# Gate and up of the first FFN: Strassen's seven block products for chunk pairs 2 to 4

### What is the reference?

```python
def _layernorm(x, axis=-1, eps=1e-05):
    m = jnp.mean(x, axis=axis, keepdims=True)
    v = jnp.var(x, axis=axis, keepdims=True)
    return (x - m) / jnp.sqrt(v + eps)
...
    def _L0_ffn_ref(x, ln_w, gate_w, up_w, down_w):
        var = jnp.mean(jnp.square(x), axis=-1, keepdims=True)
        nx = x * jax.lax.rsqrt(var + RMS_EPS) * ln_w
        g = jnp.einsum('bsh,ih->bsi', nx, gate_w)
        u = jnp.einsum('bsh,ih->bsi', nx, up_w)
        return jnp.einsum('bsi,hi->bsh', jax.nn.silu(g) * u, down_w)
    x = L0_attn_hidden_states
    x = x + 0.5 * _L0_ffn_ref(_layernorm(x, axis=-1), ...)
    x = x + _L0_attn_ref(_layernorm(x, axis=-1), ...)
    x = x + 0.5 * _L0_ffn_ref(_layernorm(x, axis=-1), ...)
```

### Which lines change?

The 2x2 block form takes as one operand two chunks by two halves of the 512 input columns, and as the other the two halves of the input columns by early and late 256 tokens. For chunk pairs 2, 3 and 4 (chunks 4 to 9) it replaces eight block products, for gate and for up, by seven (Winograd's variant of Strassen). VectorE makes four sums of the weights for each pair in the float32 raw buffers, and once four sums of the tokens, for which GpSimd first adds the tokens' high and low parts. All sums are split into high and low parts. Three partial results share a gate or up pair of banks; ScalarE copies some of them to SBUF and VectorE adds them. TensorE's down tiles of the pair before are placed between the products. The low parts of chunks 5, 7 and 9 and of down panels 3 and 4 move to VectorE, and the panel order changes. The core of the diff (left out: buffers, semaphores and the waits of the panel loads):

```diff
+WINO = [2, 3, 4]
+WINO_CHUNKS = [2 * p + e for p in WINO for e in range(2)]
+PLAIN = [c for c in range(NC) if c not in WINO_CHUNKS]
+MIX = [("g", 1), ("u", 1), ("g", 6), ("u", 6), ("g", 7), ("u", 7), ("g", 5), ("u", 5), ("g", 2), ("u", 2),
+       ("g", 4), ("u", 4), ("g", 3), ("u", 3)]
+
+
 FFN1_START = [("gu", 0), ("gu", 1), ("gu", 2), ("d", 0)]
-FFN1_STEP = [([("gu", c + 3)] if c + 3 < NC else []) + ([("d", (c + 1) // 2)] if c % 2 and c < NC - 1 else [])
-             for c in range(NC)]
-for step, panel in zip(range(6, 13), [("k", 0), ("q", 0, 0), ("q", 0, 1), ("v", 0), ("o", 0, 0), ("o", 0, 1)]):
-    FFN1_STEP[step].append(panel)
+FFN1_STEP = {0: [("gu", 3)], 1: [("d", 1), ("gu", 4)], 3: [("gu", 5)], 4: [("d", 2), ("gu", 6), ("gu", 7)],
+             6: [("gu", 8), ("gu", 9), ("d", 3)], 8: [("d", 4), ("gu", 10), ("gu", 11), ("gu", 12), ("k", 0)],
+             10: [("d", 5), ("gu", 13), ("q", 0, 0)], 11: [("d", 6), ("q", 0, 1)], 12: [("v", 0), ("o", 0, 0)],
+             13: [("o", 0, 1)]}
...
-LOW_ON_DVE = ({("gu", 1), ("d", 0)} | {("o", g, 1) for g in range(1, NG - 2)} |
+LOW_ON_DVE = ({("gu", 1), ("d", 0)} | {("gu", 2 * p + 1) for p in WINO} | {("d", 3), ("d", 4)} | {("o", g, 1) for g in range(1, NG - 2)} |
...
+            def whole(n, out):
+                tokens = slice(2 * P * n, 2 * P * (n + 1))
+                pool.wait_ge(n_hi_done, rows_to(2 * n + 1))
+                pool.wait_ge(n_lo_done, rows_to(2 * n + 1))
+                pool.tensor_tensor(out[:, :, :], f(n_hi[:, :, tokens]), f(n_lo[:, :, tokens]), ALU.add).then_inc(n_full, 1)
+
+            def s12_low(pair):
+                b = WINO.index(pair) % 2
+                pool.wait_ge(sums_high_done, made_before(pair, 2) + 1)
+                pool.tensor_tensor(s12_lo[b][:, :, :, :, :], s12[:, :, :, :, :], f(s12_hi[b][:, :, :, :, :]),
+                                   ALU.subtract).then_inc(s12_low_done, 1)
+
+            whole(0, n_early)
+            low(("gu", 2))
+            whole(1, n_late)
+            for c in range(NC):
+                for panel in FFN1_STEP.get(c, []):
+                    if panel == ("gu", 2 * WINO[1]):
+                        pool.wait_ge(t_low_done, 2)
                     low(panel)
+                if c == 3:
+                    s12_low(WINO[0])
+                elif c // 2 + 1 in WINO[1:] and c % 2 == 0:
+                    s12_low(c // 2 + 1)
             rstd_of(QT, 1)
...
+            def sums_high(pair, which):
+                b = WINO.index(pair) % 2
+                if WINO.index(pair) >= 2:
+                    act.wait_ge(mixed_done, made_before(pair - 1, len(MIX)))
+                act.wait_ge(sums_done, made_before(pair, 4) + (2, 4)[which])
+                if which == 0:
+                    act.copy(s12_hi[b][:, :, :, :, :], s12[:, :, :, :, :]).then_inc(sums_high_done, 1)
+                else:
+                    act.copy(s4_hi[b][:, :, :, :], s4[:, :, :, :]).then_inc(sums_high_done, 1)
+
+            def tokens_high():
+                for n in range(2):
+                    act.wait_ge(tokens_mixed, 2 * n + 2)
+                    act.copy(t_hi[:, 2 * n:2 * n + 2, :, :], t_full[:, 2 * n:2 * n + 2, :, :]).then_inc(t_high_done, 1)
+
+            def mix_unit(pair, panels):
+                following = pair + 1 if pair + 1 in WINO else None
+
+                act.wait_ge(mixed_done, mixed(pair, "g", 1))
+                act.copy(mix_y("g"), mix_x("g")).then_inc(mix_copied, 1)
+                act.wait_ge(mixed_done, mixed(pair, "u", 1))
+                act.wait_ge(h_done, 2 * pair)
+                act.copy(mix_y("u"), mix_x("u")).then_inc(mix_copied, 1)
+                high(panels[0])
+                act.wait_ge(mixed_done, mixed(pair, "g", 6))
+                act.copy(silu_pair[:, 1, EARLY], mix_y("g")).then_inc(mix_copied, 1)
+                act.wait_ge(mixed_done, mixed(pair, "u", 6))
+                act.copy(up_late[:, EARLY], mix_y("u")).then_inc(mix_copied, 1)
+                act.wait_ge(mixed_done, mixed(pair, "g", 7))
+                act.copy(silu_pair[:, 1, LATE], mix_z("g")).then_inc(mix_copied, 1)
+                act.wait_ge(mixed_done, mixed(pair, "u", 7))
+                act.copy(up_late[:, LATE], mix_z("u")).then_inc(mix_copied, 1)
+                high(panels[1])
+                if following:
+                    sums_high(following, 0)
+                    if panels[2][0] == "gu":
+                        high(panels[2])
+                    sums_high(following, 1)
+                else:
+                    high(panels[2])
+                act.wait_ge(mixed_done, mixed(pair, "g", 4))
+                act.activation(silu_pair[:, 0, EARLY], mix_x("g"), ACT.Silu).then_inc(mix_silu_done, 1)
+                act.wait_ge(mixed_done, mixed(pair, "g", 3))
+                act.activation(silu_pair[:, 0, LATE], mix_y("g"), ACT.Silu).then_inc(mix_silu_done, 1)
+                act.wait_ge(mix_added, made_before(pair, 4) + 3)
+                act.activation(silu_pair[:, 1, :], silu_pair[:, 1, :], ACT.Silu).then_inc(mix_silu_done, 1)
+                for c in (2 * pair, 2 * pair + 1):
+                    act.wait_ge(h_done, c + 1)
+                    act.copy(h_hi[c % HELD][:, :], hf[c % 2][:, :]).then_inc(h_hi_done, 1)
+                for panel in panels[2 if following and panels[2][0] != "gu" else 3:]:
+                    high(panel)
...
+            def sums(pair):
+                first, second = (raw[NUMBER["gu", 2 * pair + e] % RING][:, :].rearrange("p (m k n) -> p m k n", m=2, k=KT)
+                                 for e in range(2))
+                done = made_before(pair, 4)
+                dve.wait_ge(raw_in[NUMBER["gu", 2 * pair] % RING], 16 * (NUMBER["gu", 2 * pair] // RING + 1))
+                dve.wait_ge(raw_in[NUMBER["gu", 2 * pair + 1] % RING], 16 * (NUMBER["gu", 2 * pair + 1] // RING + 1))
+                if WINO.index(pair):
+                    dve.wait_ge(s12_low_done, WINO.index(pair))
+                dve.tensor_tensor(s12[:, 0, :, :, :], second[:, :, 0:2, :], second[:, :, 2:, :],
+                                  ALU.add).then_inc(sums_done, 1)
+                dve.wait_ge(sums_done, done + 1)
+                dve.tensor_tensor(s12[:, 1, :, :, :], s12[:, 0, :, :, :], first[:, :, 0:2, :],
+                                  ALU.subtract).then_inc(sums_done, 1)
+                dve.tensor_tensor(second[:, :, 0:2, :], first[:, :, 0:2, :], second[:, :, 0:2, :],
+                                  ALU.subtract).then_inc(sums_done, 1)
+                dve.wait_ge(sums_done, done + 2)
+                dve.tensor_tensor(s4[:, :, :, :], first[:, :, 2:, :], s12[:, 1, :, :, :],
+                                  ALU.subtract).then_inc(sums_done, 1)
+
+            def s4_low(pair):
+                b = WINO.index(pair) % 2
+                dve.wait_ge(sums_high_done, made_before(pair, 2) + 2)
+                dve.tensor_tensor(s4_lo[b][:, :, :, :], s4[:, :, :, :], f(s4_hi[b][:, :, :, :]),
+                                  ALU.subtract).then_inc(s4_low_done, 1)
+
+            def mix_tokens():
+                b11, b21 = n_early[:, 0:2, :], n_early[:, 2:, :]
+                b12, b22 = n_late[:, 0:2, :], n_late[:, 2:, :]
+                t1, t2, t3, t4 = (t_full[:, n, :, :] for n in range(4))
+                dve.wait_ge(n_full, 2)
+                dve.tensor_tensor(t1, b12, b11, ALU.subtract).then_inc(tokens_mixed, 1)
+                dve.wait_ge(tokens_mixed, 1)
+                dve.tensor_tensor(t2, b22, t1, ALU.subtract).then_inc(tokens_mixed, 1)
+                dve.tensor_tensor(t3, b22, b12, ALU.subtract).then_inc(tokens_mixed, 1)
+                dve.wait_ge(tokens_mixed, 2)
+                dve.tensor_tensor(t4, b21, t2, ALU.subtract).then_inc(tokens_mixed, 1)
+
+            def tokens_low():
+                for n in range(2):
+                    two = slice(2 * n, 2 * n + 2)
+                    dve.wait_ge(t_high_done, n + 1)
+                    dve.tensor_tensor(t_lo[:, two, :, :], t_full[:, two, :, :], f(t_hi[:, two, :, :]),
+                                      ALU.subtract).then_inc(t_low_done, 1)
+
+            def mix_unit(pair):
+                copies, silus, adds = made_before(pair, 6), made_before(pair, 3), made_before(pair, 4)
+                following = pair + 1 if pair + 1 in WINO else None
+                if following:
+                    sums(following)
+
+                dve.wait_ge(mix_copied, copies + 5)
+                dve.wait_ge(mixed_done, mixed(pair, "g", 5))
+                dve.tensor_tensor(silu_pair[:, 1, LATE], mix_y("g"), silu_pair[:, 1, LATE], ALU.add).then_inc(mix_added, 1)
+                dve.wait_ge(mix_copied, copies + 6)
+                dve.wait_ge(mixed_done, mixed(pair, "u", 5))
+                dve.tensor_tensor(up_late[:, LATE], mix_y("u"), up_late[:, LATE], ALU.add).then_inc(mix_added, 1)
+                if following:
+                    low(("gu", 2 * following + 1))
+
```

(210 more changed lines are left out.)

### What did one profiled run look like?

The page is one execution under the profiler, slowest core; times in us unless marked ns, Lnnn a source line. Parts: engine busy times, 40 slices in busy tenths (PEclk is TensorE's granted clock), DMA queues, the critical chain, the costliest instruction groups (busy, mean ns, idle before and its releaser), DMA issues.

```text
span 294.4 us, 4097 instructions; the slowest of 8 cores (293.8 to 294.4 us)
## 1 busy us (share of the span) xinstructions
PE 289.8 (98%) x1542; PEld 249.1 (85%) x1542; DVE 132.6 (45%) x286; ACT 161.4 (55%) x315; POOL 157.6 (54%) x88
## 2 busy tenths in 40 slices
PE   8899999999999999999999999999999999999996
PEld 8898888888888888879889898898989898878885
DVE  3874211111111113683453636374535548357673
ACT  2467242333535443245885777747865858686741
POOL 3536625266876852246395097725956183479400
PEclk9999999999999999999999999999999999999999
DMA  6955514243353643003154338470766346147911
GB/s 156 325 198 206 176 47 142 71 124 109 129 196 110 194 142 142 2 0 79 67 160 134 136 93 264 145 213 12 256 165 169 119 140 219 71 143 233 292 48 36
DMA packets 12115, 41.68 MB, mean 142 GB/s; under 512 B 1344, under 2 KB 1600, under 8 KB 12096
## 3 DMA queue, kind: packets, MB, share of 16 engines
q1 hardware_dynamic: 12096, 41.43, 44.6%
HBM read 41.16 MB, written 0.26 MB: 141 GB/s over the span
## 4 chain that ended last, share of the span: by engine, by line
PE 95%; DMA 2%; DVE 1%; ACT 0%; SPq 0%; issue 0%
PE bank L916 24%; PE bank L914 24%; PE bank L915 24%; PE bank L1083 3%; PE bank L1118 3%; PE bank L1123 2%; PE bank L1119 2%; DMA raw<-w_gu_dram 2%; PE bank L971 2%; PE bank L1098 1%; PE bank L1106 1%; PE bank L1042 1%; PE bank L1100 1%; PE bank L922 1%; PE bank L937 1%; PE bank L981 1%
## 5 line engine op out<-in xcount | busy, mean ns | idle before, releaser
L402 POOL TENSOR_TENSOR gu_lo<-raw,gu_hi 128x1024 fp32r<-128x1024 f32 x18 | 46.1, 2570 | 44.3 <-ACT gu_hi L480 44.3
L402 POOL TENSOR_TENSOR wq_lo<-raw,wq_hi 128x1024 fp32r<-128x1024 f32 x16 | 38.7, 2437 | 36.3 <-ACT wq_hi L480 29.6
L914 PE MATMUL bank<-n_hi,gu_hi 128*128 128x512 f32 (+1 forms) x104 | 39.6, 381 | 0.0
L915 PE MATMUL bank<-n_lo,gu_hi 128*128 128x512 f32 (+1 forms) x104 | 39.6, 381 | 0.0
L916 PE MATMUL bank<-n_hi,gu_lo 128*128 128x512 f32 (+1 forms) x104 | 39.6, 381 | 0.0
L704 DVE TENSOR_TENSOR hf<-bank,silu 128x512 f32<-128x512 f32 x14 | 9.7, 691 | 65.6 <-ACT silu L500 65.6
L500 ACT ACTIVATE silu<-bank 128x512 f32<-128x512 f32 x14 | 8.4, 597 | 47.7 <-PE bank L916 46.9
L914 PE MATMUL bank<-d_hi,h_hi 128*128 128x512 f32 (+1 forms) x72 | 28.2, 392 | 0.0
L916 PE MATMUL bank<-d_hi,h_lo 128*128 128x512 f32 (+1 forms) x72 | 27.7, 384 | 0.0
L915 PE MATMUL bank<-d_lo,h_hi 128*128 128x512 f32 (+1 forms) x72 | 27.6, 384 | 0.0
L480 ACT CAST gu_hi<-raw 128x1024 fp32r<-128x1024 f32 x22 | 22.8, 1052 | 4.1 <-DMA raw<-w_gu_dram 4.1
(11 more groups left out here) (179 smaller groups left out, 738.2 us busy)
## 6 DMA issues: line engine op xcount, KB each, us to landing
raw<-w_gu_dram SPq DMA_DIRECT2D x23, 512.0 KB, 4.4
raw<-w_q_dram SPq DMA_DIRECT2D x16, 512.0 KB, 4.3
raw<-w_o_dram SPq DMA_DIRECT2D x16, 512.0 KB, 4.5
raw<-w_d_dram SPq DMA_DIRECT2D x12, 512.0 KB, 5.7
raw<-w_k_dram SPq DMA_DIRECT2D x4, 512.0 KB, 4.3
raw<-w_v_dram SPq DMA_DIRECT2D x4, 512.0 KB, 3.6
x_others<-x_dram SPq DMA_DIRECT2D x3, 256.0 KB, 6.8
raw<-w_gu_dram SPq DMA_DIRECT2D x2, 256.0 KB, 6.5
```

The source lines that it names most:

```text
L402: pool.tensor_tensor(lo, raw[w % RING][:, :], f(hi), ALU.subtract).then_inc(low_pool_done, 1)
L914: pe.matmul(dst, w_hi, m_hi, start=first, stop=False)
L915: pe.matmul(dst, w_hi, m_lo, start=False, stop=False)
```

### What were the times without the change?

| what | before |
|---|---|
| time, median of 3 runs | 296.92 us |
| span of the profiled execution | 294.4 us |
| TensorE busy | 289.8 us (98%), 1542 matmuls |
| VectorE, ScalarE, GpSimd busy | 132.6, 161.4, 157.6 us |
| share of TensorE in the chain that ended last | 95% |
| granted TensorE clock | 0.999 to 1.000 on all cores |
| high part of a panel, 128x1024, ScalarE | 1052 ns mean |
| silu of a chunk, 128x512, ScalarE | 597 ns mean |
| h from a bank and silu, 128x512, VectorE | 691 ns mean |

### What did the forecast say?

TensorE was taken to bound the kernel, busy without a gap from 22.6 us to the end of the first FFN. 296.9 - 2.5 (matmuls saved) + 5.1 (late first mixed product) = 299.5 us, range 296.5 to 301.7.

### What happened to the run time?

The kernel now needs 2.2% more time.

The kernel with the change takes 303.38 us (median of 4, 302.82 to 303.75) against 296.86 us (median of 4): ratio 1.0216, 95% interval 1.0200 to 1.0233. It is 6.5 us slower; 299.5 us, in a range that ended at 301.7, was forecast. Two runs in which four cores were granted a mean clock of 0.91 or less, one of the kernel before (336.36 us) and one of the experiment on ScalarE's order (321.04 us), are left out of the comparisons.

What follows compares the result with a forecast made beforehand.

Steps and rivals of the forecast that it cites:

- The saving: Gate and up of chunks 4 to 9: 144 matmuls (32.6 us) become 252 smaller ones (30.1 us), 2.5 us gained.
- The two engines' work adds up: From 18.3 us, GpSimd's 12 to 14.4 us and VectorE's 10.5 us run one after the other, ending at 40.8 to 43.2.
- The start of the first mixed product: Product 6 of pair 2 starts at 44.2 to 46.6 us instead of 41; 3.2 to 5.6 us lost, 5.1 taken.
- The clock: TensorE's clock behind the wait for product 6 of pair 2: no term in the forecast, which priced only the wait.
- ScalarE's tail: Behind chunk 3's h: casts of h, chunk 5 and the fourth sum, then product 6's copy, 3.4 us more.
- The other side: Before product 6, VectorE and GpSimd overlap better, preparations end by 41 us, nearly the whole saving stays: 294.6 us; faster 0.15.

Runs made afterwards that it cites:

- the experiment on ScalarE's order: Kernel with the change, ScalarE reordered: casts of chunk 5 and fourth weight sum before token casts, product 6's copies before chunk 3's h cast; 304.52 us.

### Why the prediction got the direction right and the size wrong

- **Main cause.** The kernel became 6.5 us slower (296.86 to 303.38 us) because the sums for the mixed operands put VectorE and GpSimd into each other's way while TensorE had nothing else to do. VectorE operations of 0.68 us took 2.76 to 2.88 us beside GpSimd's of 2.4 us. The first product on mixed tokens started at 47.25 us instead of 42.1, and the half clock behind that wait cost 1.7 us on most cores and 2.3 us on the latest. With three of GpSimd's subtractions left out, and all of VectorE's and ScalarE's work in place, the kernel took 296.87 us.
- **The saving: right.** The forecast was 2.5 us, from 144 matmuls at 227 ns against 252 at 119 ns (these rates give 2.6 to 2.7). With the preparation of the mixed tokens left out and all 252 matmuls of the products kept, the kernel took 294.07 us beside 296.78 us before, 2.7 us less.
- **The two engines' work adds up: right.** The forecast read from one subtraction of 1.85 us that VectorE and GpSimd do not work on SBUF pairs at the same time. After the change five of VectorE's sums and low parts between 24 and 41 us show it, with 1.53 to 2.88 us instead of 0.68 or 0.69. The Trainium skill, "SBUF — State Buffer" (Who interferes with whom), says that a VectorE instruction with two SBUF inputs contends with a GpSimd instruction that reads SBUF, and that the port pair they share is an exclusive lock; the sums' 2.76 to 2.88 us against 0.68 us agree.
- **The start of the first mixed product: mis-sized.** The forecast was 44.2 to 46.6 us instead of 41, and 5.1 us for the loss; it was 47.25 us, a loss of 6.25 us. VectorE's chain ended at 44.13 us, where the sum of the two engines' work gave 43.2 at most. The difference is another collision, at 16 us, where GpSimd's first whole-token sum holds up VectorE. It had moved everything by about 1 us (TensorE's own schedule to 42.1 us), and the forecast held that to be a part of the same loss. The forecast also took the low part of chunk 1 for the victim; in truth it was the normalised tile ahead of it, 2.60 us instead of 0.55, for which TensorE waited 1.1 to 2.3 us, by core.
- **The clock: the step that failed.** The forecast priced a wait of over 3 us as if only the wait were lost, and put the lower clock behind it at nothing. The granted clock behind the wait was 0.50, and 24 matmuls took 216 ns each instead of 120. With the wait filled by 38 matmuls that serve nothing the clock stayed at full there and the kernel took 302.07 us, 1.3 us less, with the product starting no earlier; the rest did not come back, as the three latest cores of that kernel had lost 1.7 us of clock behind the wait at 16 us. By the latest core of the kernel with the change the terms are -2.5 + 6.25 + 2.3 = 6.05 us, where the trace shows 6.2 us at the end of attention. Of the 3.9 us by which the forecast was too low, the clock is 2.3 us on that core and the later start 1.15 us.
- **ScalarE's tail: right in size, but it can hardly be had back alone.** The forecast put 3.4 us of ScalarE's steps behind the sums; they took 3.1 us (44.13 to 47.25 us). With the copies moved ahead of them the kernel took 304.52 us, no less than 303.38, though the median core became 1.1 us shorter. TensorE waited 2.0, 1.4 and 1.1 us at three places, each time for VectorE.
- **The other side, 294.6 us,** was the price if the engines overlapped. With the preparation of the mixed tokens left out the kernel took 294.07 us, so it was about the right number for a condition that did not hold.

### What carries over to other kernels?

When a change trades TensorE work for sums on VectorE and GpSimd, add up the two engines' SBUF work in the stretch ahead of the first use as if it were one engine, and compare it with the time TensorE needs to get there; an average busy share of 45% (VectorE) and 54% (GpSimd) says nothing about that stretch. If the sum shows a wait of several microseconds, add the price of the lower clock behind it. Here, moving signals on a third engine split such a wait over three places and did not make the slowest core faster.

### What did the runs show of the hardware that was not expected?

- A VectorE operation with one SBUF tensor as input and two columns as scalars (the normalised tile, 128x512 float32) waited for GpSimd's sum as the two-input ones do: 2.60 us against 0.55 us. An operation that reads a bank and one SBUF tensor did not: h took 0.68 us at 25.49 us, while GpSimd worked from 25.03 to 27.83 us.
- The same length of wait gave different losses of clock by core: a mean of 0.56 to 0.74 from 47 to 53 us on the eight cores, all but core 2 after a wait of 5.0 us. At 16 us a wait of 1.1 us left the clock at full, while core 2, after 2.3 us, showed 0.86 from 18 to 30 us. In between it went either way: with the wait at 42 us filled, three cores whose longest wait was 1.6 to 1.9 us showed 0.86, and with three GpSimd subtractions left out one core kept 1.00 after 2.2 us.
